# Loads of the last stage's first two chunks on ScalarE's queue, in the space of the output weights

**Trace summary.** One profiled execution on the slowest core, in us unless ns is written; L12 is line 12 of the kernel. 1 busy time (PEld: TensorE's weight loads), 2 busy tenths in 40 slices (PEclk: granted clock), 3 DMA queues, 4 the chain that ended last, 5 costly groups with the idle time before them and its releaser, 6 DMA issues. The chain is left out here.

```text
span 3184.2 us, 39116 instructions
## 1 busy us (share of the span) xinstructions
PE 2963.8 (93%) x13344; PEld 2424.1 (76%) x13344; DVE 1583.5 (50%) x1812; ACT 1036.5 (33%) x1319; POOL 819.5 (26%) x346
## 2 busy tenths in 40 slices
PE   8999999999999999999799999999969999937998
PEld 7888788787888778788588888788848778724666
DVE  2135534312115535511266566666567777668870
ACT  3122423312212333421322333323344544411433
POOL 4444444344444444444330000000010110000000
PEclk9999999999999999999899999999989999968999
DMA  4232344544322234444422223232265454374310
GB/s 153 92 99 92 99 128 144 178 144 133 99 97 94 92 106 139 142 135 145 179 81 86 73 79 105 89 96 88 49 200 195 162 210 169 129 280 179 153 72 1
DMA packets 237764, 396.90 MB, mean 125 GB/s; under 512 B 16626, under 2 KB 153842, under 8 KB 227955
## 3 DMA queue, kind: packets, MB, share of 16 engines
q1 hardware_dynamic: 236658, 395.74, 37.7%
q0 software_dynamic: 1024, 0.07, 0.1%
HBM read 284.59 MB, written 111.15 MB: 124 GB/s over the span
## 5 line engine op out<-in xcount | busy, mean ns | idle before, releaser
L206 POOL TENSOR_TENSOR w_lo<-raw,w_hi 128x1024 fp32r<-128x1024 f32 x272 | 675.6, 2484 | 851.1 <-ACT w_hi L222 851.1
L416 PE MATMUL acc<-act_hi,w_hi 128*128 128x512 f32 x1664 | 652.9, 392 | 31.0 <-DVE act_lo L378 14.2
L418 PE MATMUL acc<-act_hi,w_lo 128*128 128x512 f32 x1664 | 649.6, 390 | 0.0
L417 PE MATMUL acc<-act_lo,w_hi 128*128 128x512 f32 x1664 | 649.5, 390 | 0.0
L222 ACT ACTIVATE w_hi<-raw 128x1024 fp32r<-128x1024 f32 x272 | 288.0, 1059 | 949.2 <-PE acc L418 936.4
L416 PEld LDWEIGHTS acc<-act_hi,w_hi 128*128 128x128 f32 x1664 | 313.8, 189 | 102.0 <-issue 17.1
L417 PEld LDWEIGHTS acc<-act_lo,w_hi 128*128 128x128 f32 x1664 | 313.8, 189 | 65.9 <-issue 1.0
L418 PEld LDWEIGHTS acc<-act_hi,w_lo 128*128 128x128 f32 x1664 | 313.6, 188 | 65.5
L326 DVE TENSOR_SCALAR stage<-acc,bias 128x512 fp32r<-128x512 f32 x64 | 47.8, 746 | 366.5 <-PE acc L418 366.0
L900 PE MATMUL proj<-s_hi,wt_hi 128*128 128x512 f32 x512 | 207.8, 406 | 20.1 <-DMA s_lo<-s_scratch 15.8
L655 POOL TENSOR_TENSOR pt<-w_t,mask 128x2048 f32<-128x2048 f32 x16 | 60.3, 3771 | 645.5 <-DVE w_t L852 645.5
(11 more groups left out here) (195 smaller groups left out, 4874.0 us busy)
## 6 DMA issues: line engine op xcount, KB each, us to landing
raw<-in_enc_w SPq DMA_DIRECT2D x272, 512.0 KB, 3.5
s_scratch<-stage SPq DMA_DIRECT2D x128, 256.0 KB, 4.4
s_hi<-s_scratch SPq DMA_DIRECT2D x16, 1024.0 KB, 4.8
s_lo<-s_scratch SPq DMA_DIRECT2D x16, 1024.0 KB, 6.8
o_scratch<-o_out SPq DMA_DIRECT2D x128, 128.0 KB, 2.4
o_scratch<-o_low SPq DMA_DIRECT2D x128, 128.0 KB, 2.4
head_o_hi<-o_scratch SPq DMA_DIRECT2D x16, 1024.0 KB, 8.3
head_o_lo<-o_scratch SPq DMA_DIRECT2D x16, 1024.0 KB, 10.3
```

What stands on the lines that cost most here:

```text
L206: pool.tensor_tensor(dst, raw[:, u, :], hi.bitcast(F32), ALU.subtract).then_inc(lo_done, 1)
L416: pe.matmul(acc[u][:, :], wh, hi[:, kk, :], start=kk == 0, stop=False)
L417: pe.matmul(acc[u][:, :], wh, lo[:, kk, :], start=False, stop=False)
L418: last = pe.matmul(acc[u][:, :], wl, hi[:, kk, :], start=False, stop=kk == KT - 1)
```

**Old kernel.**

| what | value |
|---|---|
| time, median of 3 runs | 3185.67 us (3185.35 to 3188.17) |
| profiled execution: time, span | 3186.32 us, 3184.2 us |
| TensorE, VectorE, ScalarE busy share of the span | 93%, 50%, 33% |
| granted TensorE clock, mean | 0.975 |
| TensorE busy, 2780-2800 us | 20.00 us |
| TensorE busy, 2820-2860 us | 0.00 us |
| VectorE busy, 2820-2840 us | 7.98 us |
| DMA busy share, 2820-2840 us | 0.90 |

**Computes.**

```python
# attn_r, attn_i: (1024, 4, 512); one 512x512 map pair per token
R = einsum('bnd,ned->bne', attn_r, int_Wr) - einsum('bnd,ned->bne', attn_i, int_Wi)
I = einsum('bnd,ned->bne', attn_r, int_Wi) + einsum('bnd,ned->bne', attn_i, int_Wr)
phase = arctan2(Ii * Rj - Ri * Ij, Ri * Rj + Ii * Ij)          # all pairs i, j of tokens
f = cos(phase) * strength
sup_r = einsum('bijd,bjd->bd', f, R); sup_i = einsum('bijd,bjd->bd', f, I)
sup_r, sup_i = sup_r / norm, sup_i / norm
mr = sup_r @ Mr.T - sup_i @ Mi.T;  mi = sup_r @ Mi.T + sup_i @ Mr.T
out = gelu(layernorm(sqrt(mr**2 + mi**2) @ post_W.T + post_b))
h = relu(concat([out, r_x]) @ W_top1 + b_top1); h = relu(h @ W_top2 + b_top2); y = h @ W_top3
```

**Patch.** The buffers for u, f and z of `finish` are placed where `interact` keeps the output weights, the attention outputs and the maps. ScalarE issues the loads of u, f for chunks 0 and 1 and of z for chunk 0 on its own queue behind the first tile of the last unit, once TensorE has done its last product with the output weights and the stores of tiles 0 to 25 have landed. The waits for the last stores move from the end of `interact` into `finish`, behind its weight loads and ahead of the load of chunk 2. z of chunk 1 stays on SyncE's queue, now first. VectorE makes the products of chunk 1 before the sums of chunk 0.

```diff
+def finish_head(nc, sems):
+    at = nc.sbuf_base
+    plane = 4 * D
...
+        unit=nc.alloc_sbuf_tensor_at("last_unit", [P, 2, 2, N, D], F32, offset=at),
+        flag=nc.alloc_sbuf_tensor_at("last_flag", [P, 2, N, D], F32, offset=at + 4 * N * plane),
+        z=nc.alloc_sbuf_tensor_at("last_z", [P, 2, 2, N, D], F32, offset=at + 6 * N * plane),
...
+def load_unit(engine, last, u_dram, f_dram, c):
+    v = c % 2
+    engine.dma_start(last.unit[:, v].rearrange("p r n d -> p (r n d)"),
+                 u_dram[c].rearrange("p r n d -> p (r n d)")).then_inc(last.u_in[v], 16)
+    engine.dma_start(last.flag[:, v].rearrange("p n d -> p (n d)"),
+                 f_dram[c].rearrange("p n d -> p (n d)")).then_inc(last.u_in[v], 16)
...
@@ interact, sync
             store_u(TILES - 1)
-            for b in range(ZB):
-                sp.wait_ge(z_stored[b], 16 * len(range(b, TILES, ZB)))
-            for b in range(2):
-                sp.wait_ge(f_stored[b], 16 * TILES // 2)
-            sp.wait_ge(u_stored, 16 * TILES)
@@ interact, scalar
                     roots(t + m)
+                    if m == 0 and k + 1 == UNITS:
+                        act.wait_ge(wo_done, 2 * DT * UNITS)
+                        done = BT * (UNITS - 2) + 2
+                        for b in range(ZB):
+                            act.wait_ge(z_stored[b], 16 * len(range(b, done, ZB)))
+                        for b in range(2):
+                            act.wait_ge(f_stored[b], 16 * done // 2)
+                        act.wait_ge(u_stored, 16 * done)
+                        load_unit(act, last_head, u_dram, f_dram, 0)
+                        load_z(act, last_head, z_dram, 0)
+                        load_unit(act, last_head, u_dram, f_dram, 1)
@@ finish, sync
-            load_unit(0)
-            load_z(0)
+            load_z(sp, last_head, z_dram, 1)
             for r in range(2):
                 sp.dma_start(mw[:, r, :], meas_w[r]).then_inc(meas_in, 16)
-            load_unit(1)
-            load_z(1)
...
+            TILES = CH * N
+            for b in range(ZB):
+                sp.wait_ge(last_head.z_stored[b], 16 * len(range(b, TILES, ZB)))
+            for b in range(2):
+                sp.wait_ge(last_head.f_stored[b], 16 * TILES // 2)
+            sp.wait_ge(last_head.u_stored, 16 * TILES)
             for c in range(2, CH):
                 sp.wait_ge(cos_set, c - 1)
@@ finish, vector
             products(0)
             flags(0)
+            products(1)
             sums(0)
-            products(1)
             flags(1)
```

More of the change, by code:

```diff
@@ L1015, with sem, load_z, interact @@
 LEAST = 1e-34
-def interact(nc, sems, head, wo_bias, int_w, o_dram, z_dram, u_dram, f_dram):
+ZB = 3
+Last = namedtuple("Last", "unit flag z u_in z_in z_stored f_stored u_stored")
+def finish_head(nc, sems):
+    at = nc.sbuf_base
+    plane = 4 * D
+    def sem(name):
+        return sems.enter_context(nc.semaphore(name))
+    return Last(
+        unit=nc.alloc_sbuf_tensor_at("last_unit", [P, 2, 2, N, D], F32, offset=at),
+        flag=nc.alloc_sbuf_tensor_at("last_flag", [P, 2, N, D], F32, offset=at + 4 * N * plane),
+        z=nc.alloc_sbuf_tensor_at("last_z", [P, 2, 2, N, D], F32, offset=at + 6 * N * plane),
+        u_in=[sem(f"u_in{v}") for v in range(2)], z_in=[sem(f"z_in{v}") for v in range(2)],
+        z_stored=[sem(f"z_stored{b}") for b in range(ZB)], f_stored=[sem(f"f_stored{b}") for b in range(2)],
+        u_stored=sem("u_stored"))
+def load_unit(engine, last, u_dram, f_dram, c):
[4 more added lines that the diff above has]
+                 f_dram[c].rearrange("p n d -> p (n d)")).then_inc(last.u_in[v], 16)
+def load_z(engine, last, z_dram, c):
+    v = c % 2
+    engine.dma_start(last.z[:, v].rearrange("p r n d -> p (r n d)"),
+                 z_dram[c].rearrange("p r n d -> p (r n d)")).then_inc(last.z_in[v], 16)
+def interact(nc, sems, last_head, head, wo_bias, int_w, o_dram, z_dram, u_dram, f_dram):
     UNITS = HALVES * N
@@ L1021, in interact @@
     BT = HB // P
-    ZB = 3
     with ExitStack() as ctx:
@@ L1074, in interact @@
         unit_set = sem("unit_set")
-        z_stored = [sem(f"z_stored{b}") for b in range(ZB)]
-        f_stored = [sem(f"f_stored{b}") for b in range(2)]
-        u_stored = sem("u_stored")
+        z_stored, f_stored, u_stored = last_head.z_stored, last_head.f_stored, last_head.u_stored
         block = ctx.enter_context(nc.Block())
@@ L1337, in _, with finish @@
                     last.then_inc(k_done, 1)
-def finish(nc, sems, st, meas_w, post_w, post_b, post_gb, top1_w, top2_w, top3_w, top2_b, z_dram, u_dram, f_dram, hx_dram, out):
+def finish(nc, sems, last_head, st, meas_w, post_w, post_b, post_gb, top1_w, top2_w, top3_w, top2_b, z_dram, u_dram, f_dram, hx_dram, out):
     PAIRS = [(0, 1), (1, 2), (2, 3), (0, 2), (1, 3), (0, 3)]
@@ L1362, in wait @@
                 engine.wait_ge(semaphore, count)
-        z = sb("z", [P, 2, 2, N, D])
-        unit = sb("unit", [P, 2, 2, N, D])
-        flag = sb("flag", [P, 2, N, D])
+        sb("heads", [P, 10, N, D])
+        z, unit, flag = last_head.z, last_head.unit, last_head.flag
         cos = sb("cos", [P, 2, 6, D])
@@ L1400, in finish @@
         h2p, yp, ssp = small[:, 0:T2 * P], small[0:1, T2 * P:(T2 + 1) * P], small[:, (T2 + 1) * P:(T2 + 1) * P + 1]
-        z_in = [sem(f"z_in{v}") for v in range(2)]
-        u_in = [sem(f"u_in{v}") for v in range(2)]
+        z_in, u_in = last_head.z_in, last_head.u_in
         made = sem("made4")
@@ L1481, in _ @@
                     sp.dma_start(hx[:, chunks, t, :], hx_dram[h, :, t, :].rearrange("p (c b) -> p c b", b=P)).then_inc(top_in, 16)
+            TILES = CH * N
[4 more added lines that the diff above has]
+            sp.wait_ge(last_head.u_stored, 16 * TILES)
             for c in range(2, CH):
                 sp.wait_ge(cos_set, c - 1)
-                load_unit(c)
+                load_unit(sp, last_head, u_dram, f_dram, c)
                 sp.wait_ge(sup_turned, c - 1)
-                load_z(c)
+                load_z(sp, last_head, z_dram, c)
             sp.wait_ge(y_copied, CH)
@@ L1804, in program @@
                   st, s_dram, t["wo_w"], t["int_w"], o_dram)
-        interact(nc, sems, head, t["wo_bias"], t["int_w"], o_dram, z_dram, u_dram, f_dram)
-        finish(nc, sems, st, t["meas_w"], t["post_w"], t["post_b"], t["post_gb"],
+        last_head = finish_head(nc, sems)
+        interact(nc, sems, last_head, head, t["wo_bias"], t["int_w"], o_dram, z_dram, u_dram, f_dram)
+        finish(nc, sems, last_head, st, t["meas_w"], t["post_w"], t["post_b"], t["post_gb"],
                t["top1_w"], t["top2_w"], t["top3_w"], t["top2_b"], z_dram, u_dram, f_dram, hx_dram, out)
```

**Effect.** About level: a run takes 0.25% less time than it did.

With the change the kernel took 3179.25 us (median of 11 runs, 3177.89 to 3181.29), beside 3186.78 us for the kernel before: 7.5 us less, a ratio of 0.9975 with a 95% interval of 0.9966 to 0.9985. That is faster, but about half of the 13.4 us forecast and outside the range. The profiled execution took 3177.89 us, its span 3175.7 us at a mean granted clock of 0.976.

A forecast was written before the change was run, and what follows sets the result against it. VectorE and the DMA bound the seam, then VectorE and later TensorE set the pace. 12.9 us plus the order swap's 3.06 gave 15.9; less 2.5 for late stores, 13.4 us gained: 3172.3 us, range 3168.5 to 3178.5.

The forecast's parts named there:

- The seam: Between last unit and last stage: VectorE begins at about 2819.1 instead of 2832.0, no longer awaiting store landing and first loads; 12.9 us.
- The new order on VectorE: Start of last stage: products(1) ahead of sums(0) fills VectorE's 3.06 us wait for ScalarE's first coefficients.
- The issues on ScalarE: Last unit: five load issues of 0.3 to 0.5 us fit ScalarE's 2.93 us idleness before the next tile; next to nothing.
- Late stores: Last unit: 8 MB of loads run against the stores, whose lateness goes to the end; 2.5 us taken off.
- strongest way to no gain: Last unit: load and store rows alternate, a store takes some 12 us, last three tiles each wait about 5 us; 3186 us.

**Why the prediction was wrong.**

The gain was put at 13.4 us and was 7.5. One term was mis-sized; the others held.

- **The seam, 12.9 us forecast: it held.** The last stage was to begin some 0.6 us behind the end of the last u store's issue instead of behind its landing and the first loads. It begins 1.2 us behind the start of that issue, where it was 14.0 us. With only the waits for the last stores put back, the gap between the stages was 3.57 us instead of 1.24 and the kernel took 3181.25 us, so 2.3 of the 12.9 us come from moving the waits and the rest from the early loads.
- **The new order on VectorE, 3.06 us forecast: it held.** With the old order alone put back, VectorE again waited 3.06 us for ScalarE's coefficients, 2.93 us more passed up to the cosines of chunk 1, and the kernel took 3183.58 us, 4.3 us more than with the whole change.
- **The issues on ScalarE, next to nothing forecast: it held.** The next tile's first copy has the same 2.93 us of idleness ahead of it as before, although one of the five issues took 1.50 us and not 0.3 to 0.5.
- **Late stores, 2.5 us forecast: this step failed; it was 7.5 us.** The prediction took it that a store would get about half the bandwidth and would mostly land within the 7.3 us left to it. The u store of tile 28 took 14.5 us instead of 3.1, and VectorE stood 7.34 us in front of the only u buffer, plus 0.17 us one tile later. Half the bandwidth was not what the store got: in the kernel after, from 2796 to 2806 us, SyncE's queue moved 0.55 MB and ScalarE's 3.81 MB, an eighth of the bytes for the stores. The chain of the last tiles has no slack on VectorE and ScalarE, so all of it went to the end: 12.9 - 7.51 = 5.4 us at the start of the last stage, 5.38 us seen.

With the sizes seen the sum is 12.9 + 2.9 - 7.5 = 8.3 us; the two profiled executions differ by 8.24 us from the start of the last unit to the end, the medians by 7.5.

VectorE's wait for the late u store is the main cause of the shortfall, and a run shows it: with a second u buffer in the last unit and the same loads in the same place, tiles 29 and 30 wrote u at once although tile 28's store was as late as before (14.95 us), the last stage began 5.1 us earlier and the kernel took 3173.6 us, 13.7 us below the kernel before. What did not come back are 1.90 us behind an f store and 0.47 us behind a u store. Both stores were issued while loads still ran, and took 17.5 and 9.5 us; the second wait is one that the added buffer's semaphores bring and the buffer does not need.

The prediction named this mechanism as its strongest way to no gain, with some 12 us for a store and about 5 us in each of three tiles. The store came out near that (14.5 us); the three equal waits did not. The first wait of 7.34 us let the loads drain, so the second was 0.17 us and a third did not occur. With one buffer, how the delay is dealt out mattered less than when the loads ended: with 4 KB rows the first wait fell to 3.05 us, the second rose to 4.04, and the kernel took 3178.46 us, no better that can be told.

**What to carry to other kernels.**

Before bulk loads are moved under a running stage, look at its own small transfers: take the time between a store's issue and the next write of its buffer (7.3 us here), and compare it with what the store needs when its short rows take turns with the loads' long ones (14.5 us here), not with a fair share of the bytes. If the chain there has no slack, give the store a second buffer as well; the space that took the loads also had room for one (3173.6 us instead of 3179.25). Making one store quicker only moved the wait to the next for as long as the loads ran, so price the whole stretch until the last load lands. Loads in shorter rows, which would make their turns shorter, were not tried.

**What the runs showed of the hardware that was not expected.**

A 512 KB store that lands in 3.1 us alone took 14.5 us beside 8.39 MB of loads from another engine's queue, and 10.2 us when its rows were twice as long. The two queues took turns row by row, 293 packets each in 10 us, with rows of 8 and 16 KB on the one and of 2 KB on the other. The profiled executions also differ by up to 1.7 us in one group of TensorE, the first postp of the stretch that TensorE paces (4.14 us with the waits put back, 5.37 before and after, 5.81 with the 4 KB rows), which comes behind idle time of TensorE; the granted clock from 2949 to 2956 us was 0.76 before: 0.50 (1.2 GHz) from 2951 to 2953 us and 1.00 (2.4 GHz) from 2954. A difference of 1 us between two single executions is therefore read from the seam, not from the end.
